# Four edge_rows buffers, picking ahead of decoding, and tiles of every fourth node in a graph attention layer on one core

## The diff under test

edge_rows gets four buffers instead of two, and `keep_edges` waits for the sums of four pairs before. VectorE runs `pick_sources` of the pair before between `find_codes` and `decode`. ScalarE takes the exponentials ahead of `keep_steps`, and TensorE runs both halves of `spread` ahead of `sum_edges`. The packing of the last band is divided among the slots in four steps instead of three. In all bands but the last, a tile holds every fourth of 512 nodes instead of 128 neighbours: x is then read, and the table written, in four rows that lie together, and out is written in two such rows; the packing reads every fourth float of the ring. The rows of the table are built in buffers whose rows lie together. The diff, without the path for a dense graph, which this input does not take:

```diff
@@ -110,7 +110,7 @@
     FIRST_BANDS = -(-3 // BP)
-    LAST_ORDER = ((0, 1, 2), (2, 4, 4), (4, 6, 7), (7, 9, 10), (10, 12, 12), (12, 14, 14), (14, CHUNKS, CHUNKS))
+    LAST_ORDER = ((0, 2, 2, 3), (3, 4, 5, 5), (5, 7, 7, 8), (8, 9, 10, 10), (10, 11, 12, 12), (12, 13, 13, 14), (14, 15, 15, CHUNKS))
     NB = PAIR * BLOCKS
@@ -121,10 +121,13 @@
     IN_FLIGHT = 2
-    assert BP % 2 == 0 and CHUNKS % RING == 0 and sum(LAST) == WIDE and LAST[-2:] == (1, 1)
+    EDGE_BUFFERS = 4
+    assert BP % EDGE_BUFFERS == 0 and CHUNKS % RING == 0 and sum(LAST) == WIDE and LAST[-2:] == (1, 1)
     assert len(LAST_ORDER) == 2 * BP - 1 and LAST_ORDER[BP - 1][1] >= CHUNKS // 2
     X_PARTS = 4
-    assert CODES == 352 and LW * 3 <= 512 and ROWS == PG
+    assert CODES == 352 and LW * 3 <= 512 and ROWS == PG and WIDE % ROWS == 0
+    PLAIN = WIDE // ROWS
+    assert LAST[0] < WIDE
 
@@ -171,7 +174,7 @@
         of_target = sb("of_target", [P, PAIR, EDGES])
-        edge_rows = sb("edge_rows", [P, 2, NB, LW])
+        edge_rows = sb("edge_rows", [P, EDGE_BUFFERS, NB, LW])
         place = sb("place", [P, NB])
@@ -199,8 +202,9 @@
         gap_rows = codes[0:BLOCKS_IN, 1].rearrange("p b c -> p (b c)")[:, 0:(TABLE_BLOCK - BLOCK) * ROW]
-        gathered_all = gathered[:, :, :, :].rearrange("p u n c -> p (u n) c")
-        table_rows = [gathered_all[:, w * PG:(w + 1) * PG, 0:ROW] for w in range(2 * NB // PG)]
+        gathered_all = gathered[:, :, :, :].rearrange("p u n c -> p (u n c)")
+        table_rows = [gathered_all[:, w * PG * ROW:(w + 1) * PG * ROW].rearrange("p (a c) -> p a c", c=ROW)
+                      for w in range(2 * NB // PG)]
         table_rows += [ap[:, 0:PG * ROW].rearrange("p (a c) -> p a c", c=ROW) for ap in
@@ -349,9 +353,11 @@
             for k in range(X_PARTS):
-                tiles = slice(k * T // X_PARTS, (k + 1) * T // X_PARTS)
-                sp.dma_start(x_all[:, tiles, :], x.rearrange("(t p) f -> p t f", p=P)[:, tiles, :]
-                             ).then_inc(x_in[k], 16)
+                blocks = slice(k * BLOCKS_IN // X_PARTS, (k + 1) * BLOCKS_IN // X_PARTS - PLAIN * (k == X_PARTS - 1))
+                sp.dma_start(x_all[:, blocks.start * ROWS:blocks.stop * ROWS, :].rearrange("p (c t) f -> p c t f", t=ROWS),
+                             x.rearrange("(c p t) f -> p c t f", p=P, t=ROWS)[:, blocks]).then_inc(x_in[k], 16)
+            sp.dma_start(x_all[:, T - WIDE:, :], x[N - PLAIN * BLOCK:, :].rearrange("(t p) f -> p t f", p=P)
+                         ).then_inc(x_in[X_PARTS - 1], 16)
             sp.dma_start(const_sb[:, :], consts).then_inc(S["consts_in"], 16)
@@ -433,18 +448,18 @@
             pool.wait_ge(S["consts_in"], 16 * N_CONST_DMAS)
-            with pool.Fori(0, GROUPS // ROW_BUFFERS) as i:
-                for w in range(ROW_BUFFERS):
-                    g = ROW_BUFFERS * i + w
-
-                    pool.wait_ge(S["normed"], g + 1)
-                    xs = x_all[:, bass.ds(g * PG, PG), :]
-                    nc.gpsimd.tensor_tensor(xs, xs, bias_sb.unsqueeze(1).to_broadcast([P, PG, F]), ALU.add
-                                            ).then_inc(S["biased"], 1)
-                    pool.wait_ge(S["rows_kept"], g + 2)
-                    pool.wait_ge(S["halves_kept"], g + 2)
-                    pool.dma_start(table[bass.ds(g * TABLE_BLOCK, BLOCK), :].rearrange("(a p) c -> p a c", p=P),
-                                   table_rows[w]).then_inc(rows_in[w], 16)
+            for g in range(GROUPS):
+                w = g % ROW_BUFFERS
+
+                pool.wait_ge(S["normed"], g + 1)
+                xs = x_all[:, g * PG:(g + 1) * PG, :]
+                nc.gpsimd.tensor_tensor(xs, xs, bias_sb.unsqueeze(1).to_broadcast([P, PG, F]), ALU.add
+                                        ).then_inc(S["biased"], 1)
+                pool.wait_ge(S["rows_kept"], g + 2)
+                pool.wait_ge(S["halves_kept"], g + 2)
+                rows = table[g * TABLE_BLOCK:g * TABLE_BLOCK + BLOCK, :]
+                order = "(p a) c -> p a c" if g < GROUPS - PLAIN else "(a p) c -> p a c"
+                pool.dma_start(rows.rearrange(order, p=P), table_rows[w]).then_inc(rows_in[w], 16)
 
@@ -503,12 +518,16 @@
                 blocks = WIDE // wide
-                halves = ring[:, k].bitcast(BF16).rearrange("p (s t b m e) -> p s t b m e", s=blocks, b=wide, m=P, e=2)
+                if wide == WIDE:
+                    halves = ring[:, k].bitcast(BF16).rearrange("p (s t c m a e) -> p s t c m a e", s=blocks, t=ROWS, m=P, a=ROWS, e=2)
+                else:
+                    halves = ring[:, k].bitcast(BF16).rearrange("p (s t b m e) -> p s t b m e", s=blocks, t=ROWS, m=P, e=2)
                 for s in range(blocks):
                         for t in range(ROWS):
-                            last = pe.matmul(ps_codes[:, stage, at_code:at_code + CPC], halves[:, s, t, b, :, 1],
+                            of_tile = halves[:, s, t, b // ROWS, :, b % ROWS, 1] if wide == WIDE else halves[:, s, t, b, :, 1]
+                            last = pe.matmul(ps_codes[:, stage, at_code:at_code + CPC], of_tile,
                                              pack_w[:, t, :], start=(t == 0), stop=(t == ROWS - 1))
@@ -563,7 +582,7 @@
                     b, e = k // BLOCKS, k % BLOCKS
-                    last = pe.matmul(sums[:, b * VAL:(b + 1) * VAL], edge_rows[:, u, block, C_HOT:LW],
+                    last = pe.matmul(sums[:, b * VAL:(b + 1) * VAL], edge_rows[:, at.pair % EDGE_BUFFERS, block, C_HOT:LW],
                                      gathered[:, u, block, HEADS:], start=(e == 0), stop=(e == BLOCKS - 1))
@@ -598,9 +617,9 @@
                         spread(at, 0)
+                        spread(at, 1)
                         if s is None or s >= 2:
                             sum_edges(lagged(at, 2))
-                        spread(at, 1)
 
@@ -609,19 +628,20 @@
             here += [Pair(BANDS - 1, (BANDS - 1) % 2, pair) for pair in range(BP)]
-            for at, (first, before_steps, before_spread) in zip(here, LAST_ORDER):
+            for at, (first, before_steps, before_spread, between) in zip(here, LAST_ORDER):
                 pack_last(first, before_steps)
                 spread(at, 0)
+                pack_last(before_spread, between)
+                spread(at, 1)
                 sum_edges(lagged(at, 2))
-                spread(at, 1)
             last = here[-1]
             steps(last, 1)
+            spread(last, 1)
             sum_edges(lagged(last, 2))
-            spread(last, 1)
             sum_edges(lagged(last, 1))
@@ -712,10 +732,11 @@
 
-                q, u = q_of(at), at.pair % 2
-                act.wait_ge(S["summed"], q + 1)
+                q = q_of(at)
+                if not isinstance(q, int) or q >= EDGE_BUFFERS:
+                    act.wait_ge(S["summed"], q + (3 - EDGE_BUFFERS))
                 act.wait_ge(S["edges_spread"], 2 * q + (b + 1))
-                nc.scalar.copy(edge_rows[:, u, b * BLOCKS:(b + 1) * BLOCKS, :].rearrange("p (k b) c -> p k b c", k=2),
+                nc.scalar.copy(edge_rows[:, at.pair % EDGE_BUFFERS, b * BLOCKS:(b + 1) * BLOCKS, :].rearrange("p (k b) c -> p k b c", k=2),
                                edge_view(ps_edge)).then_inc(S["edges_kept"], 1)
@@ -727,19 +748,24 @@
                 tiles = tiles_of(part)
-                first, count = (q * PAIR + n) * P, (tiles.stop - tiles.start) * P
                 z = z_out[:, at.pair % 2] if part is None else z_last
-                rows = out[first:first + count, :] if isinstance(q, int) else out[bass.ds(first, count), :]
-                act.dma_start(rows.rearrange("(b p) f -> p b f", p=P), z[:, tiles, :]
+                if isinstance(q, int) and q >= PAIRS - BP:
+                    first, count = (q * PAIR + n) * P, (tiles.stop - tiles.start) * P
+                    rows = out[first:first + count, :].rearrange("(b p) f -> p b f", p=P)
+                else:
+                    of_block = q // (ROWS // PAIR) if isinstance(q, int) else at.band * (WIDE // ROWS) + at.pair // (ROWS // PAIR)
+                    of_rows = out[of_block * BLOCK:(of_block + 1) * BLOCK, :] if isinstance(q, int) else out[bass.ds(of_block * BLOCK, BLOCK), :]
+                    rows = of_rows.rearrange("(p a b) f -> p a b f", p=P, b=PAIR)[:, at.pair % (ROWS // PAIR)]
+                act.dma_start(rows, z[:, tiles, :]
                               ).then_inc(S[f"z_stored{at.pair % 2}" if part is None else "z_last_stored"], 16)
                     if c == 0:
-                        keep_steps(at)
                         if s is None or s >= 2:
                             exponentials(lagged(at, 2))
+                        keep_steps(at)
                     if c == 1:
@@ -752,20 +778,21 @@
             here += [Pair(BANDS - 1, (BANDS - 1) % 2, pair) for pair in range(BP)]
-            for at, (first, before_steps, before_spread) in zip(here, LAST_ORDER):
```

(45 more changed lines are left out.)

## What the kernel has to compute

```python
# x (8192, 128) f32; adj (8192, 8192) f32 of 0 and 1, about 5 ones in a column, diagonal set
# weight (128, 128), att_src and att_dst (1, 4, 32), bias (128,)
h = jnp.maximum(_layernorm(x, axis=-1), 0.0)
h_prime = (h @ weight.T).reshape(n, 4, 32)
alpha_src = jnp.sum(h_prime * att_src, axis=-1)
alpha_dst = jnp.sum(h_prime * att_dst, axis=-1)
C = alpha_src[None, :, :] + alpha_dst[:, None, :]
adj_t = adj.T[..., None]
tau = adj_t * jnp.exp(jnp.maximum(0.2 * C, C))
att_weights = tau / jnp.sum(tau, axis=1, keepdims=True)
z = jnp.einsum('mnh,nhf->mhf', adj_t * att_weights, h_prime)
return x + z.reshape(n, 128) + bias
```

## Where the time went without the edit

| what | value |
|---|---|
| median of three runs | 878.97 us |
| profiled execution, its own time | 880.54 us |
| its span in the profile | 878.6 us |
| busy: TensorE, VectorE, GpSimd, ScalarE | 56%, 56%, 51%, 21% |
| chain that ended last: DMA, of it loads of the adjacency | 78%, 75% |
| rate of the DMA engines, 400 to 600 us | 379 GB/s at a busy share of 1.00 |
| rate of the DMA engines, 725 to 750 us | 296 GB/s at 0.87 |
| rate of the DMA engines, 800 to 825 us | 73 GB/s at 0.30 |
| last load of the adjacency issued | about 800 us |
| packing, 88 to 700 us | 100.36 us on TensorE, 3296 matmuls |

### Profiler output for the unedited kernel

How to read it: one execution, slowest core, us unless ns; L and a number is a source line. 1 busy time by engine, 2 the same in 40 slices (tenths; PEclk the granted TensorE clock), 3 DMA queues, 4 the chain that set the end, 5 groups by cost and what they waited for, 6 DMA issues and landing times.

```text
span 878.6 us, 18071 instructions
## 1 busy us (share of the span) xinstructions
PE 489.9 (56%) x6161; PEld 467.2 (53%) x6161; DVE 489.0 (56%) x2055; ACT 180.5 (21%) x375; POOL 447.5 (51%) x422
## 2 busy tenths in 40 slices
PE   0556526365756656554556565654655576576643
PEld 0456426365656555543556465554655476575643
DVE  5632148164766186635656386617665468686842
ACT  1121203221222212121221222221222132222210
POOL 1252303733665537550765356552765266767673
PEclk9985656677777767666777777766677776787767
DMA  8999999999999999999999999999999998997221
GB/s 240 404 401 389 397 402 404 391 400 398 394 392 379 394 399 384 393 387 348 393 381 377 390 390 371 396 369 368 393 377 391 385 372 292 340 297 188 47 52 35
DMA packets 119032, 305.31 MB, mean 348 GB/s; under 512 B 11255, under 2 KB 44951, under 8 KB 118928
## 3 DMA queue, kind: packets, MB, share of 16 engines
q1 hardware_dynamic: 96624, 273.75, 83.1%
q0 software_dynamic: 13600, 26.21, 9.4%
q10 hardware_dynamic: 8720, 4.20, 1.6%
HBM read 299.69 MB, written 8.65 MB: 351 GB/s over the span
## 4 chain that ended last, share of the span: by engine, by line
DMA 78%; issue 7%; POOL 5%; DVE 5%; SPq 3%; PE 0%; POOLq 0%; DVEq 0%; ACT 0%
DMA ring<-in_adj 75%; POOL gathered L458 5%; DMA gathered<-node_table,src_idx 2%; SPq L353 1%; DVE codes_left L897 0%; DVE top_at L895 0%; SPq L381 0%; DVE top_at L906 0%; DVE top_code L891 0%; SPq L355 0%; DVE top_code L902 0%; PE ps_edge L566 0%; SPq L361 0%; DVE rest L932 0%; DVE bit_at L957 0%
## 5 line engine op out<-in xcount | busy, mean ns | idle before, releaser
L458 POOL DMA_INDIRECT gathered<-node_table,src_idx x384 | 411.9, 1073 | 340.9 <-DVE src_idx L1002 199.5
L511 PE MATMUL ps_codes<-pack_w,ring 128*128 128x22 bf16 x4096 | 123.6, 176 | 222.9 <-DMA ring<-in_adj 221.7
L511 PEld LDWEIGHTS ps_codes<-pack_w,ring 128*128 128x128 bf16 x4096 | 118.8, 100 | 232.1 <-issue 157.9
L551 PE MATMUL ps_edge<-row_steps,of_target 128*128 128x149 f32 x768 | 159.3, 376 | 46.4 <-ACT edge_rows L718 36.0
L551 PEld LDWEIGHTS ps_edge<-row_steps,of_target 128*128 128x128 f32 x768 | 142.6, 256 | 53.7 <-issue 41.9
L566 PE MATMUL ps_sum<-gathered,edge_rows 128*128 128x132 f32 x744 | 112.1, 318 | 28.7 <-DVE gathered L1028 28.7
L566 PEld LDWEIGHTS ps_sum<-gathered,edge_rows 128*128 128x128 f32 x744 | 110.2, 233 | 31.3 <-DVE gathered L1028 31.1
L718 ACT COPY edge_rows<-ps_edge 128x894 f32<-128x894 f32 x64 | 57.9, 905 | 249.9 <-PE ps_sum L566 181.5
L891 DVE MAX8 top_code<-codes 128x8 f32<-128x352 f32 x64 | 30.4, 515 | 84.9 <-ACT codes L666 84.9
L666 ACT COPY codes<-ps_codes 128x176 f32<-128x176 f32 x112 | 34.6, 309 | 190.9 <-PE ps_codes L511 178.7
L1028 DVE TENSOR_TENSOR gathered<-gathered 128x1536 f32<-128x1536 f32 (+1 forms) x33 | 56.4, 1710 | 1.1
(11 more groups left out here) (122 smaller groups left out, 585.3 us busy)
## 6 DMA issues: line engine op xcount, KB each, us to landing
ring<-in_adj SPq DMA_DIRECT2D x112, 2048.0 KB
ring<-in_adj SPq DMA_DIRECT2D x16, 1024.0 KB
ring<-in_adj SPq DMA_DIRECT2D x16, 512.0 KB
ring<-in_adj SPq DMA_DIRECT2D x32, 256.0 KB
gathered<-node_table,src_idx POOLq DMA_INDIRECT x384, 2.6
out<-z_out ACTq DMA_DIRECT2D x31, 128.0 KB, 7.1
node_table<-gathered POOLq DMA_DIRECT2D x12, 264.0 KB, 7.1
const_sb<-in_consts SPq DMA_DIRECT2D x1, 631.0 KB, 8.8
```

Source lines behind the costliest of these rows:

```text
L458: pool.indirect_dma_start(gathered[:, u, b, 0:ROW], None, table[:, :], bass.IndirectOffsetOnAxis(src_idx[:, u, b:b + 1], 0), bounds_check= ...
L511: last = pe.matmul(ps_codes[:, stage, at_code:at_code + CPC], halves[:, s, t, b, :, 1], pack_w[:, t, :], start=(t == 0), stop=(t == ROWS - 1))
L551: last = pe.matmul(ps_edge[:, e // 3, (e % 3) * LW:(e % 3 + 1) * LW], of_target[:, b, e * P:(e + 1) * P], row_steps[:, u, b, ROW_AT:], sta ...
```

## Timing with the edit

New time over old: 0.9957, so close to no change.

The changed kernel takes 874.64 us (median of 20 runs, 869.1 to 879.56) against 877.83 us for the kernel before in the same sessions: a ratio of 0.9957 (95% interval 0.9941 to 0.9973), so it is faster by 0.4%, or 3.2 us by the medians. 861 us in a range of 852 to 872 was predicted.

The account below looks back on a forecast made before the run. The adjacency stream was taken to bound the kernel until about 800 us, then a tail of about 79 us bound by handing pairs between engines. Tail 11 + longer runs 4 + finer packing 3 = 18 us; 879 - 18 = 861 us, range 852 to 872.

Parts of the forecast that it names:

- the way to a slower kernel: Packing: weights read from every fourth float make 4096 loads dearer, TensorE delays every band, about 895 us; slower chance 0.08.
- the longer runs: Stream: x, table and out move in longer runs, 4 us for all three, at most 3 us of it for out.
- The tail: Last pairs after about 800 us, some 79 us bound by the engines' handing on of pairs: 11 us to gain.
- two late slots: Tail: 3.83 us of GpSimd idling for indices saved in each of two slots, some 8 us.
- inside the last: Tail, within the last slot: about 3 us more saved.
- finer packing of the last band: Last band: removes some of the 6.3 us in which the load queue waited for TensorE, 3 us.

## Review

### Why the prediction was wrong

**The main cause.** The change held gains of about 14 us, and the weights of the packing matmuls took about 10 us of them back. Reading them from every fourth float of the ring raised a chunk's 32 packing matmuls from 1.0 to 2.1 us (123.6 to 245.4 us in all). With the weights read from neighbouring floats again, and everything else changed, the kernel took 864.28 us (ratio 0.9846, interval 0.9815 to 0.9877) instead of 874.64 us. (That kernel leaves out the matching of tiles to nodes, so its edges go to other targets; its matmuls and gathers are as many, 6161 and 384.) That time would have been inside the predicted range.

**The step that failed.** The prediction saw this danger and named it as the way to a slower kernel, at about 895 us, but put it at nothing in the sum, because one chunk's packing of about 1 us had the 5.5 us in which a chunk arrives to hide in. The price of the weights came, and this slack did not hide it. One chunk's packing beside one chunk's arrival was the wrong measure, as TensorE also works through the pairs, and the packing of a chunk that has landed stands behind that work. In the changed kernel TensorE waited 9.75 us for VectorE's degrees (the counts of sources that its next matmuls need), packed one chunk, spread and summed edges, and came to the next chunk only 12.8 us after the one before. The ring of four buffers had no room in the meantime: the load queue waited 11.2 us for TensorE, and from 526 to 530 us the DMA engines were busy to 0.16 and moved 45 GB/s, against 384 GB/s in the stretch from 200 to 685 us. Some 3.4 us of loading are lost in this one stall (an estimate: 84% of 4 us). In the chain of work that ended last, TensorE went from 0% to 19% and DMA from 78% to 56%; with the weights from neighbouring floats it was 6% and 73%.

**Why it counted here and hardly in the old order.** Put into the kernel before by itself, the dear packing cost 1.2 us (ratio 1.0014, 1.0001 to 1.0028); under the new order without the longer runs it cost 5.4 us by the medians and 7.8 us by the ratios, and in the full change 10.4 and 9.7 us. So it is the new order that makes it count. Within the order, picking ahead of decoding is shown to matter: it makes the degrees later, 11.4 us instead of 9.8 us after the begin of a band. With picking put back behind decoding in all but the last two bands, the kernel took 866.52 us with the packing as dear as ever, 8.1 us less than the full change, and the load queue's longest wait for TensorE fell from 11.2 to 7.9 us. That the longer runs add to the price is not shown. They let the stream start at 15.4 us instead of 20.0 us, and TensorE then falls behind in the first band, where the load queue waited for it 26.8 us; but with picking put back it still waited 23.0 us there, and the time was 866.52 us all the same.

**The tail, forecast at 11 us.** The prediction expected that the last pairs would be handed on faster, 8 us in two late slots and 3 us inside the last. The mechanism was right: in the last slot but one the second copy into edge_rows came 5.6 us after the slot's begin instead of 7.4 us, and GpSimd's idle time ahead of the gathers fell from 3.83 to 0.54 us. From the first slot of the last band but one to the last slot it took 120.0 us instead of 127.35 us; that is 7.3 us, near the 8 us forecast, but partly by luck. The last two gaps between slots, where the forecast placed its gain, add up to 33.8 us instead of 35.3 us, 1.5 us less; the rest came in the five gaps ahead of them. Inside the last slot 0.6 us came instead of 3 us, since GpSimd still idled 3.82 us for the indices of the pair before the last. From the begin of the last band but one to the end, the six kernels traced with the new order took 172.6 to 178.4 us and the two with the old order 184.6 and 185.9 us, so this gain does not hang on the packing. The new order alone, with its finer packing of the last band, took the kernel before to 869.2 us, a ratio of 0.9876 (0.9843 to 0.9908), or 9 us by the medians and 11 us by the ratio; 14 us were forecast for these two together.

**The longer runs, forecast at 4 us.** Added to the new order with the weights from neighbouring floats, they are worth 4.9 us by the medians (869.2 to 864.28 us) and 2.6 us by the ratios, with overlapping runs; added with the weights from every fourth float, next to nothing (874.56 to 874.64 us). The stores' queue fell from 1.6% to 1.4% of the span, about 1.9 us; the earlier start of the stream, 4.6 us, was larger than that, and the prediction had not foreseen where it would come from. Issuing the loads of x took the queue 10.24 us before and 2.65 + 0.53 = 3.2 us after; issuing the constants behind them took 6.50 us instead of 3.46 us, and 4.6 us were left at the first load of the adjacency.

**The finer packing of the last band, forecast at 3 us.** The load queue's wait for TensorE in that band fell from 6.3 to 0.5 us, as forecast; what this is worth by itself was not measured.

**What is not the cause.** The granted clock was lower after, 0.66 against 0.71 between 200 and 685 us, but with the weights from neighbouring floats it was 0.67 in the same stretch, and there the 10 us were back:

```profile
200.00:685.00 485.00, 385.17 (x3729) 375.62 (x3729) 277.15 (x1140) 103.00 (x201) 260.24 (x243) 0.66 1.00 384
```

```profile
200.00:685.00 485.00, 298.42 (x3813) 286.66 (x3812) 277.30 (x1140) 104.29 (x203) 255.65 (x240) 0.67 1.01 386
```

The first row is the changed kernel, the second the one with weights from neighbouring floats; the columns are PE, PEld, DVE, ACT and POOL busy, granted clock, DMA share and GB/s. TensorE is busy 86.8 us more in the first, at nearly the same clock.

**What stays open.** How the 10 us divide among the picking, the rest of the order and the earlier start cannot be read: the changed kernel with weights from neighbouring floats and picking put back was not run, and positions are single executions, while the changed kernel's runs spread over 10 us. Spreading both halves ahead of the sums also stands between two chunks in the stall at 526 us; what it costs there was not separated. Which of the two spreads ahead of the sums, the four buffers and the picking carries the order's 9 to 11 us was not separated either.

### What to carry to other kernels

A layout that makes transfers longer is paid for by whoever reads the data next; price that reader's access pattern before counting the gain, and look for a form in which the reader's steps stay short. Judge the slack of an engine that works through one list by its longest stretch away from the work in question, not by that work's own share of the time: here doubled packing cost 1.2 us in one order of work and about 10 us in another, where other work stood ahead of it for longer than the ring could cover. And a reordering made for the tail should be tried in the tail alone; here picking ahead in the last two bands only kept the tail's gain and took 866.52 us.

### What the runs showed of the hardware

The price of weight loads rose with the distance between two reads in the same partition, and most of the rise came between 8 and 16 bytes. 32 packing matmuls with loads of 128 bf16 weights each took 1.0 us at 4 bytes between two reads, 1.2 us at 8 bytes and 2.1 us at 16 bytes; the mean weight load was 101, 116 and 160 ns in the whole execution of the changed kernel with weights from neighbouring floats, from every second and from every fourth, the last band's loads at 4 bytes among them. The Trainium skill, Advanced Engine Details and Errata, section SBUF Cachelines, has lines of 16 bytes and says that at least two hits on a line are needed to absorb the access latency. The runs agree for the large step between 8 and 16 bytes; the 0.2 us that 8 bytes cost over 4 is small beside it, but there.
